# Moving the sums over states, the softplus, the gate and two small copies in a state-space and attention kernel

## The diff under test

1. The sums over states of most groups of four stand two steps later among the selecting matmuls (sum_at), away from the steps whose input product GpSimd forms.
2. GpSimd forms the input product of inputs 3, 7, 11, 15, 23 and 27 instead of every fourth of 32; VectorE takes over inputs 19 and 31.
3. The products with C go round eight slots instead of six; the two new ones lie in xr.
4. The small pass's softplus stands in front of pass 1's coefficients on ScalarE, and its matmul in front of theirs on TensorE.
5. The gate (matmul, Silu and its table loads) moves into the loop, to input 2 on ScalarE, in two halves.
6. The two parts of nm are copied on two queues: the head by SyncE as soon as it is there, the rest by ScalarE; both by ScalarE in the first phase of an attention.

```diff
--- before.py
+++ after.py
@@ -41,6 +41,8 @@
 PASS_W = (L, L, W3)
 SUM_LATE = 6
 SUM_AFTER_NORM = 8
+POOL_INPUTS = (3, 7, 11, 15, 23, 27)
+STATES = 8
 
 Y_AT, MEAN_AT, CENTER_AT, SQUARE_AT, VAR_AT, ROOT_AT, SCALE_AT = 3, 5, 4, 5, 7, 7, 8
 RATES = (1, 6, 12, 18)
@@ -188,6 +190,7 @@
         dBx_slot = lambda n: (work[:, 2, :], work[:, 3, :], yv[:, 2, :])[n % 3]
         h_of = lambda n: (work[:, 4, :], work[:, 5, :], work[:, 1, :])[n % 3]
         u_copy = work[:, 0, :]
+        hC_slot = lambda n: work[:, 6 + n % STATES, :] if n % STATES < 6 else xr[:, n % STATES - 6, :]
         sel32 = work[:, 0, :].rearrange("p (g m) -> p g m", g=8)
         sq = PT[:, 0, :, :]
         rstd = PT[:, 1, :, :]
@@ -234,14 +237,14 @@
         rests_in = sig("rests_in", 4)
         rests_pool = sig("rests_pool", 8)
         d_ps, u_ps = sig("d_ps", 48), sig("u_ps", 48)
-        dA_sb, dBx_sb = sig("dA_sb", 64), sig("dBx_sb", 40)
-        u_sb, dBx_pool = sig("u_sb", 8), sig("dBx_pool", 8)
+        dA_sb, dBx_sb = sig("dA_sb", 64), sig("dBx_sb", 3 * SG - len(POOL_INPUTS))
+        u_sb, dBx_pool = sig("u_sb", len(POOL_INPUTS)), sig("dBx_pool", len(POOL_INPUTS))
         scanned, hC_sb, y_ps = sig("scanned", 96), sig("hC_sb", 48), sig("y_ps", 12)
         y_sb = sig("y_sb", 6)
         lm_ps, lm_d, lm_sq, lv_ps = sig("lm_ps", 4), sig("lm_d", 4), sig("lm_sq", 4), sig("lv_ps", 4)
         lv_ln, lv_rs, ln_n = sig("lv_ln", 4), sig("lv_rs", 4), sig("ln_n", 4)
         levels = sig("levels", 10)
-        z_ps, z_sb, gated = sig("z_ps", 2), sig("z_sb", 1), sig("gated", 1)
+        z_ps, z_sb, gated = sig("z_ps", 2), sig("z_sb", 2), sig("gated", 1)
 
         o_ps, x_new = sig("o_ps", 16), sig("x_new", 16)
 
@@ -313,12 +316,11 @@
                                          piece[32 * j:32 * j + 32, 1, part, :].bitcast(F32)).then_inc(stackedk[g][j].sem, 16)
                         if j + ahead < GH:
                             queries(j + ahead)
-                for ph in range(PHASES):
+                for ph in range(1, PHASES):
                     g, c = divmod(ph, NC)
-                    sp.wait_ge(*nm_rest(b, PHASES * a + ph + 1))
-                    for part in range(2):
-                        sp.dma_start(QS[96 + part:97 + part, c, GH * g:GH * g + GH, :].bitcast(F32),
-                                     nm[:, part, :].bitcast(F32)).then_inc(nm_in.sem, 16)
+                    sp.wait_ge(*nm_head(b, PHASES * a + ph + 1))
+                    sp.dma_start(QS[96:97, c, GH * g:GH * g + GH, :].bitcast(F32),
+                                 nm[:, 0, :].bitcast(F32)).then_inc(nm_in.sem, 16)
 
             def sample(b, last):
                 sp.wait_ge(*x_new(b, 4))
@@ -392,11 +394,13 @@
 
                 for n in range(3 * SG):
                     ps, at = n // SG, PASS_AT[n // SG]
-                    if n >= 6:
-                        pool.wait_ge(*y_ps(b, (n - 6) // 4 + 1))
+                    if n >= STATES:
+                        pool.wait_ge(*y_ps(b, (n - STATES) // 4 + 1))
+                    if n == 6:
+                        pool.wait_ge(*xr_free(b, 16))
                     if n == 0:
                         pool.wait_ge(*crep_sb(b, 3))
-                    slot = work[:, 6 + n % 6, :]
+                    slot = hC_slot(n)
                     h = h_of(n)
                     if n == 0:
                         pool.wait_ge(*rests_pool(b, 8))
@@ -538,18 +542,14 @@
                 head_of_step(0)
                 coefficient(0, Brep, brep_ps, brep_sb, 2)
                 head_of_input(0)
-                coefficient(1, Brep, brep_ps, brep_sb, 2)
-                coefficient(1, Crep, crep_ps, crep_sb, 4)
-                act.wait_ge(*z_ps(b, 2))
-                act.activation(xg[:, 0, :], PS[:, 2:4, :].rearrange("p a n -> p (a n)"), ACT.Silu,
-                               bias=v("in_b", 1)).then_inc(z_sb.sem, 1)
-                act.preload_act_table_set("natural_log_exp_and_others")
                 magnitude(2)
                 decayed(2)
                 quadratic(2)
                 logarithm(2)
+                coefficient(1, Brep, brep_ps, brep_sb, 2)
+                coefficient(1, Crep, crep_ps, crep_sb, 4)
+                coefficient(2, Brep, brep_ps, brep_sb, 1)
                 head_of_step(1)
-                coefficient(2, Brep, brep_ps, brep_sb, 1)
                 coefficient(2, Crep, crep_ps, crep_sb, 4)
                 head_of_input(1)
                 head_of_step(2)
@@ -569,9 +569,19 @@
                     act.activation(t, t, ACT.Exp, scale=-0.5).then_inc(lv_rs.sem, 1)
 
 
+                def gate():
+
+                    act.wait_ge(*z_ps(b, 2))
+                    for c in range(NC):
+                        act.activation(xg[:, 0, c * N:c * N + N], PS[:, 1 - c, :], ACT.Silu,
+                                       bias=v("in_b", 1)).then_inc(z_sb.sem, 1)
+                    act.preload_act_table_set("natural_log_exp_and_others")
+
                 for n in range(3 * SG):
                     ps = n // SG
                     g = scan_group(n)
+                    if n == 2:
+                        gate()
                     if on_pool(n):
                         act.wait_ge(*u_ps(b, n + 1))
                         if pool_inputs(n) > 0:
@@ -662,6 +672,15 @@
                         act.wait_ge(*o_raw(b, j))
                     act.activation(lr[:, :], PS[:, 1, :], ACT.Exp, scale=-1.0).then_inc(den_rc.sem, 1)
 
+                def copy_part(ph, part):
+
+                    g, c = divmod(ph, NC)
+                    act.wait_ge(*(nm_head, nm_rest)[part](b, PHASES * a + ph + 1))
+                    act.dma_start(QS[96 + part:97 + part, c, GH * g:GH * g + GH, :].bitcast(F32),
+                                  nm[:, part, :].bitcast(F32)).then_inc(nm_in.sem, 16)
+
+                copy_part(0, 0)
+                copy_part(0, 1)
                 for ph in range(PHASES):
                     for kt in range(KT):
                         i = key_step(a, ph, kt)
@@ -674,6 +693,8 @@
                             act.wait_ge(*s_ps(b, 2 * i + pr + 1))
                             act.activation(PT[:, i % PT_RING, 2 * pr:2 * pr + 2, :], PS[:, 2 + 2 * pr:4 + 2 * pr, :],
                                            ACT.Exp, scale=SCALE).then_inc(p_sb.sem, 1)
+                        if kt == TURN_AT and ph < PHASES - 1:
+                            copy_part(ph + 1, 1)
                         if kt == 0 and ph >= 1:
                             reciprocals(PHASES * a + ph - 1)
                         if a == 1 and ph == PHASES - 1 and kt == ROOT_IN:
@@ -981,7 +1002,7 @@
                 up(y2, y3, WW // 4)
                 up(y1, y2, WW // 2)
                 dve.wait_ge(*xr_free(b, 16))
-                dve.wait_ge(*z_sb(b, 1))
+                dve.wait_ge(*z_sb(b, 2))
                 dve.tensor_tensor(work[:, 11, :], y1, xg[:, 0, :], ALU.mult).then_inc(gated.sem, 1)
                 for m in range(CT):
                     for c in range(NC):
@@ -1261,28 +1282,29 @@
                 if b > 0:
                     pe.wait_ge(*x_new(b - 1, 16))
                 coeff(0, 2, w_xb, brep_ps)
+                coeff(2, 0, Wd, pre_ps)
                 pe.wait_ge(*brep_sb(b, 1))
                 coeff(1, 2, w_xb, brep_ps)
                 pe.wait_ge(*crep_sb(b, 1))
                 coeff(1, 4, w_xc, crep_ps)
-                pe.wait_ge(*brep_sb(b, 2))
-                for c in range(NC):
-                    linear(2 + c, w_in, 1, xg, c, z_ps)
-                coeff(2, 0, Wd, pre_ps)
                 coeff(2, 1, w_xb, brep_ps)
                 pe.wait_ge(*crep_sb(b, 2))
                 coeff(2, 4, w_xc, crep_ps)
+                pe.wait_ge(*brep_sb(b, 3))
+                linear(1, w_in, 1, xg, 0, z_ps)
 
                 def sum_states(q, c):
 
                     ps = q // 4
                     pe.wait_ge(*hC_sb(b, 4 * q + 4))
+                    if q == 0 and c == 0:
+                        pe.wait_ge(*z_sb(b, 2))
                     if q == 4:
                         pe.wait_ge(*y_sb(b, 1))
                     if q == 8:
                         pe.wait_ge(*y_sb(b, 2))
                     for j in range(4):
-                        hc = work[:, 6 + (4 * q + j) % 6, :]
+                        hc = hC_slot(4 * q + j)
                         src = hc[:, c * N:c * N + N] if ps < 2 else hc[:, c * N:c * N + W3]
                         ins = pe.matmul(PS[32 * j:32 * j + 32, c, 0:N if ps < 2 else W3], ysel[:, q % 4, :], src,
                                         start=(q % 4 == 0), stop=(q % 4 == 3), skip_group_check=True)
@@ -1306,7 +1328,6 @@
                     ins.then_inc(lv_ps.sem, 1)
 
                 pe.wait_ge(*crep_sb(b, 3))
-                pe.wait_ge(*z_sb(b, 1))
                 for n in range(3 * SG):
                     ps, at, w = n // SG, PASS_AT[n // SG], PASS_W[n // SG]
                     g = scan_group(n)
@@ -1327,6 +1348,8 @@
```

(6 more changed lines are left out.)

## The program it belongs to

```python
def _ssm(x, xw, dtw, dtb, Al, Dv, g, be):
    xd = einsum('bdl,kd->blk', x, xw)
    dts, Bs, Cs = xd[..., :8], xd[..., 8:24], xd[..., 24:]
    delta = softplus(einsum('blr,dr->bld', dts, dtw) + dtb)
    dA = exp(delta[..., None] * -exp(Al))
    dBx = delta[..., None] * Bs[:, :, None, :] * xt[..., None]
    # h = h * dA + dBx along L; y = sum over 16 states of h * C
    y = ys + xt * Dv
    return _layernorm(y, g, be)
# f1 (L = 1024) in both directions, f2 (256) and f3 (64) in both directions, summed with upsampling
out = out1 * silu(z)
return _conv1x1(out, out_w, out_b)
# attention: 8 heads of 32, 1024 tokens
attn = softmax(q @ k.T / sqrt(32));  out = attn @ v
```

## The kernel as it stood

| | |
|---|---|
| time, median of 3 runs | 5007.52 us (5001.81 to 5014.78) |
| time of the profiled execution | 5008.71 us |
| its span | 5007.0 us |
| TensorE (PE) busy | 4130.5 us, 82% |
| VectorE (DVE) busy | 3559.5 us, 71% |
| GpSimd (POOL) busy | 2205.8 us, 44% |
| ScalarE (ACT) busy | 2164.6 us, 43% |
| mean granted TensorE clock | 0.876 |

### One profiled run, no edit

The page is one execution under the profiler, slowest core; times in us unless marked ns, Lnnn a source line. Parts: engine busy times, 40 slices in busy tenths (PEclk is TensorE's granted clock), DMA queues, the critical chain, the costliest instruction groups (busy, mean ns, idle before and its releaser), DMA issues. The chain is left out here.

```text
span 5007.0 us, 46959 instructions
## 1 busy us (share of the span) xinstructions
PE 4130.5 (82%) x17450; PEld 1976.1 (39%) x17450; DVE 3559.5 (71%) x4904; ACT 2164.6 (43%) x2623; POOL 2205.8 (44%) x777
## 2 busy tenths in 40 slices
PE   5699976999769997699976999769896798967988
PEld 2254432444324443244433444334443344423443
DVE  6865787657776577765777757877678675786756
ACT  4334453335533355243552435524355242652525
POOL 4731546315464155540555505555056450564505
PEclk8799987999879997799977999779997799977999
DMA  1020200201002110021100210002200012001120
GB/s 39 0 60 1 51 9 0 60 16 36 9 0 60 22 31 9 1 60 28 24 9 9 52 36 16 9 9 52 48 4 9 21 40 51 1 9 26 27 51 10
DMA packets 62967, 125.92 MB, mean 25 GB/s; under 512 B 18825, under 2 KB 21001, under 8 KB 62482
## 3 DMA queue, kind: packets, MB, share of 16 engines
q1 hardware_dynamic: 62738, 122.91, 10.6%
HBM read 12.23 MB, written 8.39 MB: 4 GB/s over the span
## 5 line engine op out<-in xcount | busy, mean ns | idle before, releaser
L1039 DVE TENSOR_REDUCE mx<-PS 128x1 f32<-128x512 f32 x2048 | 1280.0, 684 | 418.2 <-PE PS L1407 416.9
L675 ACT ACTIVATE PT<-PS 128x1024 f32<-128x1024 f32 x1024 | 999.9, 1021 | 856.6 <-PE PS L1512 847.4
L430 POOL TENSOR_TENSOR piece<-PT 128x2048 f32<-128x2048 f32 x48 | 220.2, 4588 | 1890.5 <-ACT PT L675 1890.5
L1407 PE MATMUL PS<-KS,QS 96*128 96x512 f32 x2048 | 841.4, 470 | 66.8 <-DVE mx L1039 29.4
L430 POOL TENSOR_TENSOR piece<-piece,PT 128x2048 f32<-128x2048 f32 x192 | 880.1, 4584 | 16.4 <-ACT PT L675 1.5
L1512 PE MATMUL PS<-QS,KS 98*128 98x512 f32 x2048 | 670.4, 419 | 41.2 <-DMA QS<-nm 41.0
L410 POOL TENSOR_TENSOR work<-work,Crep 128x1024 f32<-128x1024 f32 x256 | 605.0, 2392 | 57.6 <-PE PS L1287 37.1
L1407 PEld LDWEIGHTS PS<-KS,QS 96*128 96x128 f32 x2048 | 374.5, 197 | 566.7 <-DVE mx L1039 401.3
L1460 PE MATMUL PS<-PT,Vt 128*32 128x512 f32 x4096 | 548.1, 607 | 26.5 <-DVE oT L1063 19.3
L1327 PE MATMUL PS<-dstk,sel 128*128 128x512 f32 (+1 forms) x640 | 292.5, 529 | 230.9 <-DVE work L924 93.7
L1512 PEld LDWEIGHTS PS<-QS,KS 98*128 98x128 f32 x2048 | 382.2, 197 | 247.2 <-ACT PT L675 110.8
(11 more groups left out here) (222 smaller groups left out, 5359.8 us busy)
## 6 DMA issues: line engine op xcount, KB each, us to landing
QS<-piece SPq DMA_DIRECT2D x384, 128.0 KB, 2.4
KS<-piece SPq DMA_DIRECT2D x384, 128.0 KB, 2.4
xin<-x SPq DMA_DIRECT2D x8, 1024.0 KB
out<-xr SPq DMA_DIRECT2D x8, 1024.0 KB, 4.0
W<-wpack SPq DMA_DIRECT2D x2, 1024.0 KB
QS<-nm SPq DMA_DIRECT2D x128, 8.0 KB, 1.9
W<-wpack SPq DMA_DIRECT2D x1, 576.0 KB
W<-wpack SPq DMA_DIRECT2D x2, 256.0 KB
```

The source lines that it names most:

```text
L430: pool.tensor_tensor(total, first, PT[:, i % PT_RING, :, :], ALU.add).then_inc(sum_pool.sem, 1)
L675: act.activation(PT[:, i % PT_RING, 2 * pr:2 * pr + 2, :], PS[:, 2 + 2 * pr:4 + 2 * pr, :], ACT.Exp, scale=SCALE).then_inc(p_sb.sem, 1)
L1039: dve.tensor_reduce(mx[:, at, cc:cc + 1], PS[:, row_slot(n, cc), :], AX.X, ALU.max).then_inc(r_max.sem, 1)
L1407: pe.matmul(PS[:, row_slot(n, cc), :], QS[0:kd, c, h, q * P:q * P + P], KS[0:kd, h, cc * N:cc * N + N], start=True, stop=True).then_inc(r_ ...
```

## Expected

Bound by the chain between VectorE and what feeds it, in attention by TensorE; 5007 - 52 (front) - 77 (waits) + 19 (two inputs) + 8 (gate) - 24 (copies) = 4881 us, range 4830 to 4945.

## On the chip

Run time went down by 3.3%.

| | before | after |
|---|---|---|
| time, median of 4 runs | 5008.69 us (5001.81 to 5014.78) | 4844.27 us (4840.97 to 4848.6) |
| ratio to before | | 0.9673, 95% interval 0.9656 to 0.9689 |
| time of the profiled execution, its span | 5008.71, 5007.0 us | 4841.43, 4839.6 us |
| PE, DVE, ACT, POOL busy (us) | 4130.5, 3559.5, 2164.6, 2205.8 | 4086.9, 3560.9, 2154.5, 2176.3 |
| mean granted TensorE clock | 0.876 | 0.894 |

The kernel is 164 us faster; 126 us were forecast. VectorE is as busy as before (3560.9 us), so what it lost is idle time.

The account below looks back on a forecast made before the run.

Parts of the forecast that it names:

- Front, forecast 52 us: Front of the stage: softplus ahead of ScalarE's coefficient copies and gate takes 6.5 us per sample off, 52 us in all.
- Waits before the input products, forecast 77 us: Scan loop: moving TensorE's sums two steps later, with eight slots, removes about half of VectorE's 153.4 us idle, 77 us.
- the loop as a whole, forecast -77 + 19 + 8 = -50 us: Scan loop: 77 us fewer waits, 19 us back for two inputs moved to VectorE, 8 us charged for the gate.
- The 8 us for the gate: Scan loop: the gate, near 4 us, mostly fits ScalarE's idle time; charged 1 us per sample, 8 us.
- Two inputs from GpSimd to VectorE, forecast a loss of 19 us: Scan loop: two inputs per sample go from GpSimd to VectorE, 16 x 1.21 = 19 us back.
- Copies on two queues, forecast 24 us: Attention: TensorE waits for two row copies at all 64 turns; two queues bring 48 turns 0.5 us each, 24 us.
- The way to slower that the forecast named: Loop waits only move, gate's 4 us in chain, early softplus waits for later coefficients; about 5045 us; slower 0.03.

## Afterwards

### Why the prediction was right, and where it was too small

The forecast was 4881 us, with 4830 to 4945 as range; the kernel took 4844 us, against 5009 before (ratio 0.9673, 95% interval 0.9656 to 0.9689). Direction and range held. The gain was 164 us instead of 126.

**Main cause.** The loop over the state inputs (77 us of the gain by the stretches of the trace) and the front of the stage (58 us) carry it, and attention with what lies around it the remaining 31 us. In the loop it is two parts together, the later sums over states and the eight product slots. With both undone and all else kept, the kernel took 4907.9 us, 64 us more, and the loop 166.45 us per sample, as good as the 167.03 before. TensorE's granted clock in pass 1 moved with the waits: 0.78 before, 0.88 after, 0.79 with both undone. The matmuls of a sum took 1.94 us behind a stop of TensorE, against 1.07 us ahead of it; how much of the loop's gain is this clock and how much the order itself, no run separates.

**Front, forecast 52 us: right.** The step said that VectorE's 6.78 us before the small pass's softplus come from ScalarE doing two coefficient copies and the gate with two table loads first. In the profile after, that wait (53.7 us in all) is gone altogether, and nothing took its place: the stretch from the last negated maxima of one sample's second attention to the next sample's first input product, which holds the front, fell from 82.73 to 75.53 us. With the order of the front and the place of the gate as before the kernel took 4901.1 us, 57 us more. The coefficients that now come later were not needed earlier.

**Waits before the input products, forecast 77 us: right in size, incomplete in cause.** They fell from 153.4 to 82.6 us, by 70.8. The forecast said that TensorE's sums over states stood where they hold up VectorE, and saw the eight slots as a mere condition for moving them. With the sums alone at their old steps the kernel took 41 us more, with the sums and six slots both back 64 us more, and with six slots alone 110 us more. The two parts need each other: a later sum holds its slots longer, so with six slots GpSimd stood 186.5 us for the sums (94.7 before the change, 1.9 after). With six slots the new place of the sums is a loss of 46 us. Part of the old waits was a ring through three engines, seen in one sample of the old trace: GpSimd stood 6.42 us for a slot, TensorE 3.49 us for GpSimd's product, VectorE 2.85 us for TensorE.

**The term that was mis-sized: the loop as a whole, forecast -77 + 19 + 8 = -50 us, measured -77 us.** VectorE's busy and idle time in the loop tell where the difference lies. The 8 us for the gate were charged beside the waits, though its cost shows in them: with the gate ahead of the loop pass 0 was 1.04 us per sample shorter, but pass 1 and the small pass 0.81 us longer, so that it costs 2 us in all. Waits of VectorE's scans for GpSimd's input products had not been counted; they fell from 8.8 to 0.2 us. And VectorE's busy time rose by 2.7 us instead of 19, although it does the 16 products. Part of this is work that is stretched without showing as a wait: the product that normalizes y has both inputs in SBUF and took 1942 ns in the mean before and 1199 ns after, 11.9 us in 16 products, because GpSimd's product starts behind it now instead of ahead of it; the rescaling of y gave 2.1 us of that back. The rest is that records of instructions that follow without a gap overlap by about 0.1 us, and there are more of these: the overlaps in the loop came to 81 us before and 87 us after. Set against the forecast: 8 for the gate, 8.6 for the scans, 16.3 (19 - 2.7) for the busy time, less 6.2 (77 - 70.8) for the waits before input products, is the missing 27 us.

**Two inputs from GpSimd to VectorE, forecast a loss of 19 us: right in the price of the work, too large in what it costs.** The 16 products of 1.21 us are there (294.0 to 313.0 us). With the inputs given back to GpSimd the kernel took 4835.1 us, 9 us less, as 12.7 us of other waits came back. The intervals of the two ratios overlap (0.9643 to 0.9672 against 0.9656 to 0.9689), so that this part brings nothing is shown, and a cost of 9 us is not: in the loop itself the difference was 1.5 us for eight samples, and most of the rest lies behind it, where TensorE's granted clock was 0.93 instead of 0.89 in three of eight samples.

**Copies on two queues, forecast 24 us: right in size by luck.** The step said that TensorE waits at every phase of an attention for the two rows of negated maxima, and that issuing them on two queues saves 0.5 us at 48 of the 64 turns; the 16 first turns, where both rows stay on one queue, were put at nothing. With both copies on SyncE again the kernel took 4871.0 us, 27 us more. But from the maxima to the first score matmul the time fell by 1.13 us at the 16 first turns (4.83 to 3.70 us), by 0.43 us at the 16 last ones, and by nothing at the 32 in the middle. The first turns gained because SyncE was still issuing other copies when the rows were there, and ScalarE was free. The sum of these, 25 us, is near the forecast; the places are not. And not all of the 27 us is that wait: 2.0 us per sample lie in the stretch from the last maxima of the first attention to the first of the second, where TensorE was granted 0.98 of its full clock in six of eight samples, against none before and one with the copies on one queue. What brings the higher clock there stays open.

**The way to slower that the forecast named** was that waits only move, that the gate's 4 us stand in the chain, and that the coefficients come late. None of it happened in this size: the waits fell by 70.8 us, the gate cost 2 us, the coefficients cost nothing that shows.

### What to carry to other kernels

When several engines run in order, ask for each moved instruction what it holds while it waits: moving a consumer later needs buffers for as much longer, and the two belong in one change (here 41 us more with the sums over states at their old steps, 110 us more with six slots instead of eight, 64 us more with both). Count a stall at every engine that it passes through and, beside the waits, look at the mean duration of VectorE's instructions on SBUF: a change of GpSimd's timing moves them. For a small copy, look at what its queue is still issuing when its data is there; the queue that is free can matter more than the number of queues. Work with a late need, such as a gate, can go into the loop for nearly nothing where its engine is idle.

### What the runs showed of the hardware

Two VectorE instructions whose tiles all lie in SBUF were held by a GpSimd product that ran when they started, and the other way round. The product that normalizes y took 1.63 to 2.24 us where GpSimd's product was running at its start, as in all 16 cases before the change, and 1.20 us in all 16 after it; where VectorE's started first, at 1362.93, GpSimd's at 1363.15 took 3.19 us instead of 2.37. The rescaling of y with one tile as input took 0.78 us alone and 2.93 us when a GpSimd product started with it; scans and input products, which read PSUM and one tile of SBUF, took 2.28 and 1.2 us throughout. The lines after the change, VectorE and GpSimd:

```profile
1362.93 1.20 DVE L908 TENSOR_TENSOR yv<-yv,xg 128x1024 f32<-128x1024 f32 x1
```
```profile
1363.15 3.19 POOL L414 TENSOR_TENSOR work<-work,Crep 128x1024 f32<-128x1024 f32 x1 [0.68 <-DVE work L945]
```

The Trainium skill, page "SBUF — State Buffer", section "SBUF: two separate sides", describes this as an exclusive lock of a pair of ports that VectorE and GpSimd share: whoever starts first has it for the whole instruction, and the other is blocked. The traces agree: where VectorE's product had 0.98 us left (1.20 - 0.22), GpSimd's lost 0.82 us, near the whole remainder.

A change of ScalarE's table set cost 1.28 us and little else: in the loop the exponential ended at about 1280.71, the load ran from 1280.73, the second load from 1284.32 for 1.28 us, and the next exponential started at 1285.61.

```profile
1279.62 1.09 ACT L593 ACTIVATE PS<-PS,Aneg 128x1024 f32<-128x1024 f32 x1 [3.42 <-PE PS L1348]
1280.73 1.28 ACT L576 ACT_TABLE_LOAD   x1
1283.03 1.26 ACT L576 ACTIVATE xg<-PS,V 128x512 f32<-128x512 f32 x2 [1.02 <-PE PS L1234]
1284.32 1.28 ACT L578 ACT_TABLE_LOAD   x1
1285.61 1.09 ACT L593 ACTIVATE PS<-PS,Aneg 128x1024 f32<-128x1024 f32 x1
```

The Trainium skill, page "ScalarE: Activation LUTs", section "What ACT_TABLE_LOAD costs", gives about 1.28 us for the load and about 2.66 us for every switch with its drain. The load agrees; the drain of 1.38 us doesn't show here between instructions that stand 0.01 to 0.03 us apart, and the measurement decides.
